# Two products that nobody reads in every step of the third attention, written to a bank that the stream leaves unused there

**Profile.** The page is one execution under the profiler, slowest core; times in us unless marked ns, Lnnn a source line. Parts: engine busy times, 40 slices in busy tenths (PEclk is TensorE's granted clock), DMA queues, the critical chain, the costliest instruction groups (busy, mean ns, idle before and its releaser), DMA issues. The chain is left out here.

```text
span 3032.5 us, 42837 instructions
## 1 busy us (share of the span) xinstructions
PE 2115.0 (70%) x13457; PEld 1452.5 (48%) x13457; DVE 1725.9 (57%) x4319; ACT 1141.4 (38%) x2744; POOL 663.4 (22%) x904
## 2 busy tenths in 40 slices
PE   3530685689856896589847895679758895588483
PEld 3330442456444653456444654457445644355352
DVE  2336548565765668465865667464856667463132
ACT  0320332355433553255324553245324543254251
POOL 2015013401251014300250015200250014200101
PEclk9775876699768986799678986799568976797795
DMA  6120141203040313313140413222140403201402
GB/s 174 42 71 0 20 118 35 80 19 116 24 131 20 93 42 87 87 28 107 30 140 5 117 31 96 64 63 72 38 132 5 128 20 95 62 22 32 138 1 59
DMA packets 263744, 200.39 MB, mean 66 GB/s; under 512 B 28708, under 2 KB 236964, under 8 KB 262980
## 3 DMA queue, kind: packets, MB, share of 16 engines
q1 hardware_dynamic: 257348, 184.77, 21.6%
q0 software_dynamic: 6144, 12.60, 1.4%
HBM read 151.18 MB, written 35.49 MB: 62 GB/s over the span
## 5 line engine op out<-in xcount | busy, mean ns | idle before, releaser
L1227 ACT ACTIVATE mid_room<-ps 128x512 f32<-128x512 f32 x256 | 152.5, 598 | 181.3 <-PE ps L937 167.8
L1181 ACT ACTIVATE late_room<-ps 128x384 f32<-128x384 f32 x256 | 125.5, 490 | 205.1 <-PE ps L862 193.1
L1193 ACT ACTIVATE late_room<-ps,late_neg_max 128x128 f32<-128x128 f32 (+1 forms) x512 | 186.4, 419 | 26.1 <-DVE late_neg_max L1563 23.7
L1586 DVE TENSOR_REDUCE mid_room<-ps 128x2 f32<-128x512 f32 x256 | 163.5, 685 | 38.4 <-PE ps L924 35.9
L1562 DVE TENSOR_REDUCE late_neg_max<-ps 128x1 f32<-128x128 f32 x256 | 73.7, 288 | 196.2 <-PE ps L854 185.5
L935 PE MATMUL ps<-mid_pool 48*128 48x256 bf16 x512 | 169.6, 331 | 20.8 <-DVE max_rows L1601 20.3
L1028 PE MATMUL ps<-mid_pool 128*128 128x128 f32 x544 | 122.8, 362 | 83.8 <-DMA mid_pool<-moe_small 58.0
L937 PE MATMUL ps<-max_rows,of_unit 96*128 96x256 bf16 x512 | 171.8, 336 | 0.0
L1742 DVE TENSOR_TENSOR early_pool<-ps,early_pool 128x1024 f32<-128x1024 f32 x128 | 150.7, 1218 | 20.6 <-ACT early_pool L1283 16.3
L852 PE MATMUL ps<-late_aT,heads_T 128*128 128x256 f32 x512 | 161.3, 398 | 0.0
L1265 ACT ACTIVATE mid_room<-ps,mid_pool 128x128 f32<-128x128 f32 x272 | 84.9, 363 | 181.5 <-PE ps L1028 181.1
(11 more groups left out here) (378 smaller groups left out, 5382.1 us busy)
## 6 DMA issues: line engine op xcount, KB each, us to landing
mid_pool<-in_m_w_dram SPq DMA_DIRECT2D x272, 128.0 KB, 2.1
early_pool<-m_folded_w SPq DMA_DIRECT2D x88, 256.0 KB, 3.2
early_pool<-in_m_w_dram SPq DMA_DIRECT2D x88, 256.0 KB, 3.1
mid_pool<-mid_room SPq DMA_DIRECT2D x192, 64.0 KB
heads_T<-in_m_w_dram SPq DMA_DIRECT2D x176, 64.0 KB
mid_pool<-moe_small SPq DMA_DIRECT2D x136, 65.0 KB, 2.0
mid_room<-moe_sorted_in SPq DMA_DIRECT2D x32, 256.0 KB, 3.0
moe_sorted_out<-mid_room SPq DMA_DIRECT2D x32, 256.0 KB
```

Of the source, the lines that this page charges most:

```text
L1193: ins = act.activation(probs[s][:, n % RING, qt, 0:w], ps[:, bank, qt * P:qt * P + w], ACT.Exp, bias=neg_max[s][:, n % RING, qt:qt + 1])
L1227: act.activation(probs_T[s][:, n % (2 * QUAD), :], ps[:, B + slots.index(("unit", n)) % S_BANKS, :], ACT.Exp)\
L1586: dve.tensor_reduce(all_max[:, :, n], ps[:, B + n % S_BANKS, :].rearrange("p (q k) -> p q k", q=2), AX.X, ALU.max, negate=True).then_inc(s ...
```

**Old kernel.**

- median of 3 runs: 3022.74 us
- lowest and highest: 3008.53 and 3372.55 us
- profiled execution: 3033.68 us, its span 3032.5 us
- mean granted TensorE clock in it: 0.781
- PE busy, with 13457 products: 2115.0 us, 70% of the span
- DVE busy: 1725.9 us, 57%
- ACT busy: 1141.4 us, 38%
- POOL busy: 663.4 us, 22%

**Task.**

```
q = (x @ Wq.T) ...  k = (x @ Wk.T) ...  v = (x @ Wv.T) ...
att = softmax(einsum('bnqd,bnkd->bnqk', q, k))
att2 = att6[:, :, 0, :, 0, :] - lam * att6[:, :, 1, :, 1, :]
out = _rmsnorm(einsum('bnah,bhnd->bnad', att2, v)) * (1 - LAMBDA_INIT)
return out @ Wo.T + bo
```

**Modification.** In every one of the 45 steps PE gets two products more, with `ones_bf` stationary and `tri` four times side by side as 512 moving columns, into bank 2 of the EARLY stream. They wait for nothing, raise no semaphore, and nothing reads what they write.

```
+                    def keep_busy(n):
+
+                        for _ in range(n):
+                            pe.matmul(ps[:, s.last_bank, :], ones_bf[:, :],
+                                      tri[:, :].unsqueeze(1).broadcast_to([P, BANK // P, P]), start=True, stop=True)
+
                     def qkv(t):
...
                     for t in range(TILES + 1):
                         if 2 <= t < TILES:
                             qkv(t)
-                        yield from steps(len(DIFF_PARTS))
+                        for _ in DIFF_PARTS:
+                            keep_busy(2)
+                            yield
                     yield from steps(2)
```

**Outcome.** New time over old: 0.9946, so faster.

| | before | after |
|---|---|---|
| median of 20 runs each, side by side | 3014.20 us | 3000.61 us |
| ratio of the two, 95% interval | | 0.9946 [0.9922, 0.9971] |
| profiled execution, its span | 3033.7, 3032.5 us | 3016.4, 3015.1 us |
| mean granted clock in it | 0.781 | 0.837 |

The kernel became faster by 0.54%, some 16 us. By the 2% bound that is "no change", as forecast, and 3001 us lies within the range of 2985 to 3105. But the interval leaves out 1, and the forecast of 1.1% slower has the wrong sign. Adding 720 products made the kernel shorter. (A few executions of most kernels are far longer, up to 8398 us before the change; every ratio here leaves them out.)

What follows compares the result with a forecast made beforehand. No engine is full; PE sets the pace in the last lora heads, then DVE until the experts. 6 x 5.0 + 3 = +33 us on 3033.7 gives 3067, 3056 on the median's scale; range 2985 to 3105.

Steps and rivals of the forecast that it cites:

- To the first L820 of MID: Fifth block, 15 steps before MID's first L820: 10.3 us of products less 5.3 given back, 5.0 us late.
- The cost: One product takes 0.22 us at full clock and 0.43 at half; before MID's first L820 they add 10.3 us.
- a third: Share of 1458.5 to 1490.3 that turns to full clock: 4.0 us less, and 1.3 us less on three steps.
- the prediction's own ratio of 0.62: At full clock the work of the 31.8 us from 1458.5 to 1490.3 shrinks to about 0.62 of its length.
- rival A: The clock stays full over the 45 steps: 2980 us, or 2969 on the median's scale; chance 0.15.
- 1490.3 to 1512.3: Fifth block, five steps, 2.2 to 4.3 us where PE has 5.4 us idle: 0, bounds -3 and +2.
- 1512.3 on: Seven steps ahead of LATE's expert block and third `qkv`, 6.0 us at half clock, hidden by `qkv`'s 15.8 us wait.
- MID's expert loop: 1530.2 to 1561.7: 18 steps, 7.9 us at full clock, PE 9.9 us idle: 0, bounds +5.6 and -1.
- rival B: The clock doesn't move and gaps are not where the products are: 3150 us, or 3139 median scale; chance 0.24.
- The second block: 12 steps ahead of L820, some 6.5 us, where DVE waits only 0.4 us; half is taken, +3 us.
- DVE's wait for L820: Sign in blocks three to eight: growth from 6.5 us to 10 or 13 was expected; shrinking means rival A.
- The mark for the clock: Sign over the 45 steps: rise from 0.64 to 0.75 to 0.85; above 0.9 is rival A, below 0.7 rival B.

Runs made afterwards that it cites:

- the five products in the hole: The changed kernel with one product ahead of each of five MID head steps between steps 10 and 11, none in the last 25 steps: 2970.38 us, ratio 0.9855.

**Why the prediction was wrong.**

The step that failed is the size of the offset in "To the first L820 of MID": 10.3 us of cost less 5.3 that the clock gives back, 5.0 us a block late. The mechanism is the one that the step describes; what the clock gives back was taken too small, and idle time that the products fill was taken as nothing. In the fifth block the stretch came out 0.5 us longer, not 5.0; over the six blocks it is 273.0 us with the products, and 284.0, 274.6 and 268.9 in the three traces without products there, where the forecast added 30. That is most of the distance from the forecast of +33 us to the measured -16.

- **The cost was right.** In the fifth block 10 of the 15 steps ran at full clock and 5 at half: 20 x 0.22 + 10 x 0.43 = 8.7 us. The forecast had six and nine, 10.3, and took 1.3 off for three that turn: 9.0. The pace at half clock shows in the rows above: from 1481.12 to 1482.30 are 1.18 us, 0.33 of them for L937 itself, so 0.85 for two. At full clock 1453.79 to 1454.23 are 0.44 us, 0.21 of them for L937, so some 0.22 for one.
- **What was given back was not 4.0 us.** The stretch without the new products had 14.5 us at full clock and 31.8 at half, and the stretch of before above. With them it had 28.1 and 18.6. Less the products, the work of before has 23.7 us at full and 14.3 at half, so 31.8 - 14.3 = 17.5 us of half-clock stretch turned, over half of it where I took a third. PE's idle time, 46.3 - 44.0 = 2.3 us, became 0.3, so 2.0 us were filled, which the prediction excluded ("slivers that the products don't fill"). 8.7 - 2.0 leaves 6.7, and the stretch grew by 0.5: 6.2 us were given back where I took 4.0 for the clock. By the prediction's own ratio of 0.62 the 17.5 us give 6.7.
- **And one block in six held the clock** and took 39.6 us, rival A's own case. For that block A forecast -5.5 a block, measured are 39.6 against an average of 46.0 for the 18 blocks without products there, -6.4. Over six blocks this stretch then became 3 us shorter against that average, where the forecast was +30. Rival A is what the five products in the hole bring about, with 2970 us where A said 2969, though not by its terms: before L820 they gain 5.2 us a block (40.8 against 46.0) where A had 5.5, and 1.1 behind it (39.3 against 40.4) where A had 3. That the two times agree is luck: A took 54 us off 3023, and these products took 43 off the 3014 measured beside them.
- **Why a third was taken.** The argument was that PE is busy for 95% of the half-clock stretch, so that being occupied doesn't lift the clock. That reading was correct, and the conclusion, that more products would hardly lift it, wasn't. The run with 32 rows separates the two: products that occupy PE equally lift it or not, by the rows they use. MID's heads use 48 and 96 rows, and their strips only 32 of the stationary columns; together they occupy PE and don't hold the clock. That the strips' few columns have a part in it is argued and not tried. The trace of before had both kinds, and I weighed only the share of busy time. The gap that the prediction names, from 1458.5 to 1465, is the one behind the sixth step, and there the clock held in the changed kernel: the fifth block is at 1.00 for 28.1 us. What the prediction didn't see is the gap behind the tenth step, which in the trace of before lies in the half-clock part; that one lacked five products.
- **1490.3 to 1512.3, forecast 0, and 1512.3 on, forecast 0.** Over six blocks L820 to the fourth `qkv` is 236.8 us against 240.1 to 244.3 in three kernels without products there: -0.6 to -1.2 a block, within the bounds. The third `qkv` waits 14.7 us where it waited 15.8, so the seven steps ahead of it are hidden, as said.
- **MID's expert loop, forecast 0 with a bound of +5.6.** 191.7 against 191.0 us, +0.1 a block. Its clock rises from 0.80 to 0.90 and the idle time takes the products. The bound was too small, and so was rival B's reason against itself, that "products that fill PE can hardly lower" the clock there: with 32 rows they lower it from 0.80 to 0.50. With the clock at half the loop is 12 us longer a block, since the loop's own float32 products slow down as well and PE is busy for 43.8 of 44.9 us.
- **The second block, forecast +3.** The stretch before L820 is 22.5 us with the products and 21.5 without: +1.0.
- **What would show it.** 14177 products: yes. DVE's wait for L820 grows from 6.5 to 10 or 13: it grew to 8.0 in the fifth block and shrank to 0.4 in the sixth. From the first step to L820, 48 us forecast, 38 with rival A and 53 with B: 43.6 in the fifth block and 36.4 in the sixth, and 53.0 with 32 rows. The clock in the 45 steps between 0.75 and 0.85: it is 0.81 in the fifth block (0.80 before L820, 0.76 behind it, 0.90 in the expert loop), as forecast for a time that was not. The mark for the clock could not tell 5 us late from none.

A part stays open: of the 16 us of the ratio the traces show 11.2 in the six blocks, and two traces of the kernel before differ by 12.5 there (2016.6 and 2004.1). Where in the block the gain of the changed kernel is made is not shown; what is shown is that the rows of the products decide about the clock, and that the clock held over the whole stretch is worth 5 us a block.

**What to carry to other kernels.**

Where a stretch is bound by PE at half clock, ask what the products there use of the array, not only how busy PE is: in this kernel products of few rows filled PE's time and didn't hold its clock, and 35 full ones among them, at 0.22 us each, made a stretch of 46.0 us one of 40.8. Place them where the full products are missing, and not evenly: five in the right gap did what thirty around it did not, and twice as many around it made the kernel slower. A clock that stands on an edge gives different outcomes block by block, so price the two ends and count the blocks rather than take one value for all.

**What the runs showed of the hardware that was not expected.**

- Two products of 512 columns last 1.03 us with 32 rows and 1.06 with 128 at half clock, but over the same stretch the granted clock is 0.64 with the former and 0.80 with the latter.
- Products of 32 rows can lower the clock: in MID's expert loop it is 0.50 in four of six blocks with them, 0.74 to 0.81 in the kernels without new products there, and 0.90 to 0.96 with two of 128 rows a step.
- The clock stays at half while PE is busy without a pause: 18.6 us at 0.50 with PE busy for all 18.6 in the changed kernel. It can also rise while PE stays busy: after 10.3 us at 0.50 in the fourth block with the first 15 steps alone.
- How long a block takes differs between blocks with the same instructions: 46.8 and 39.6 us in one trace; 46.8, 46.2, 43.8, 41.2 and 39.7 in that of the first 15 steps.
- Extra work can shorten an engine's busy time: 13807 products in 2082.9 us against 13457 in 2115.0 and 2097.6.
